# Softmax sums of dense attention inverted on ScalarE, with rows, projections, input and first norm laid out anew

**Trace summary.** The page is one execution under the profiler, slowest core; times in us unless marked ns, Lnnn a source line. Parts: engine busy times, 40 slices in busy tenths (PEclk is TensorE's granted clock), DMA queues, the critical chain, the costliest instruction groups (busy, mean ns, idle before and its releaser), DMA issues.

```text
span 2242.4 us, 30431 instructions; the slowest of 8 cores (2219.9 to 2242.4 us)
## 1 busy us (share of the span) xinstructions
PE 1924.1 (86%) x9153; PEld 814.5 (36%) x9336; DVE 993.4 (44%) x1648; ACT 951.6 (42%) x1137; POOL 579.1 (26%) x615
## 2 busy tenths in 40 slices
PE   6778777777776659989998999999999999899997
PEld 2222222222232234344344344444434434434443
DVE  2544444444446644442542533443444454353522
ACT  0345455544553324713733552452471372464210
POOL 3322222422214123321422431311322131142100
PEclk9889888988888979999999999999999999999998
DMA  8222254622416465788688676456545635633753
GB/s 122 48 47 46 41 84 104 111 40 38 95 61 160 135 175 160 155 188 197 166 186 205 181 182 192 160 160 193 171 131 171 191 127 171 188 117 109 197 151 102
DMA packets 118382, 306.14 MB, mean 137 GB/s; under 512 B 15698, under 2 KB 20562, under 8 KB 115508
## 3 DMA queue, kind: packets, MB, share of 16 engines
q1 hardware_dynamic: 105156, 232.22, 32.9%
q0 software_dynamic: 13072, 71.97, 20.3%
HBM read 325.75 MB, written 67.63 MB: 175 GB/s over the span
## 4 chain that ended last, share of the span: by engine, by line
PE 68%; DVE 13%; issue 7%; ACT 6%; DMA 5%; SPq 0%; POOL 0%; DVEq 0%; ACTq 0%; POOLq 0%
PE PS L845 22%; PE PS L866 10%; PE PS L639 6%; PE PS L755 5%; PE PS L578 4%; PE PS L620 3%; PE PS L743 3%; PE PS L801 3%; PE PS L574 2%; PE PS L816 2%; DMA M<-wfB 2%; PE PS L729 2%; PE PS L706 2%; DVE M L966 2%; PE PS L783 2%
## 5 line engine op out<-in xcount | busy, mean ns | idle before, releaser
L845 PE MATMUL PS<-M 128*128 128x512 bf16 (+1 forms) x2672 | 652.1, 383 | 20.1 <-DMA M<-wfB 9.9
L1193 ACT ACTIVATE M<-PS,DS 128x1024 bf16<-128x1024 f32 (+1 forms) x288 | 298.7, 1066 | 271.0 <-DVE PS L943 215.6
L845 PEld LDWEIGHTS PS<-M 128*128 128x128 bf16 (+1 forms) x2752 | 259.2, 99 | 323.8 <-issue 57.6
L866 PE MATMUL PS<-M 128*128 128x512 bf16 (+1 forms) x1373 | 336.7, 382 | 2.2 <-issue 0.3
L639 PE MATMUL PS<-M 128*128 128x512 bf16 (+3 forms) x623 | 195.1, 415 | 115.9 <-DVE M L966 111.5
L1145 DVE SCALAR_TENSOR_TENSOR M<-PS,COL,M 128x512 bf16<-128x512 f32 (+1 forms) x176 | 131.1, 748 | 367.3 <-PE PS L845 297.1
L1489 POOL TENSOR_TENSOR M<-M,MSK 128x256 bf16<-128x256 bf16 (+1 forms) x152 | 139.0, 914 | 331.7 <-ACT M L1295 331.3
L1295 ACT ACTIVATE M<-PS,LMX 128x1024 bf16<-128x1024 f32 (+3 forms) x152 | 158.7, 1044 | 109.4 <-PE PS L783 107.3
L866 PEld LDWEIGHTS PS<-M 128*128 128x128 bf16 (+1 forms) x1408 | 136.8, 98 | 168.1 <-issue 33.0
L578 PE MATMUL PS<-M 128*128 128x512 bf16 x491 | 159.5, 422 | 22.4 <-DMA M<-xT 19.1
L1473 POOL TENSOR_TENSOR M<-M 128x512 bf16<-128x512 bf16 x64 | 71.3, 1119 | 373.0 <-DVE M L1065 315.7
(11 more groups left out here) (111 smaller groups left out, 2225.3 us busy)
## 6 DMA issues: line engine op xcount, KB each, us to landing
M<-wfB SPq DMA_DIRECT2D x520, 256.0 KB, 3.4
wfB<-wfH POOLq DMA_DIRECT2D x64, 512.0 KB, 7.6
M<-wlB SPq DMA_DIRECT2D x64, 512.0 KB, 4.3
wlB<-wlH POOLq DMA_DIRECT2D x16, 512.0 KB, 7.2
M<-boH POOLq DMA_DIRECT2D x16, 512.0 KB, 11.1
M<-TrigH SPq DMA_DIRECT2D x8, 1024.0 KB, 7.0
x1spill<-M SPq DMA_DIRECT2D x16, 512.0 KB, 2.7
xmid<-M SPq DMA_DIRECT2D x16, 512.0 KB, 5.3
```

The costliest lines, as they stand in the source:

```text
L845: mm = e.matmul(out, w[:, c, 0:rows], v.HN[n % 2][:, c, :], start=c == 0, stop=c == 7)
L866: mm = e.matmul(k.bank(i // 2, i % 2), v.MC[0:rows, kk, 128 * i:128 * i + 128], w[0:rows, kk % 2, :], start=kk == 0, stop=kk == 21)
L1193: e.activation(v.A[:, n % 7, :, lo:512], s[:, :, lo:512], AF.Exp, bias=v.bias[p % 2][:, u.qt:u.qt + 1]).then_inc(*k.s.prob.tick(n))
```

**Timings so far.**

| what | before |
|---|---|
| median of 3 runs | 2243.74 us (2243.03 to 2245.89) |
| profiled execution: its own time, span | 2244.21 us, 2242.4 us |
| spans of the 8 cores | 2219.9 to 2242.4 us |
| busy TensorE / VectorE / ScalarE / GpSimd | 1924.1 / 993.4 / 951.6 / 579.1 us |
| granted TensorE clock, mean of the cores | 0.938 to 0.942 |
| TensorE's first matmul after the load of the input (xT) | 19.1 us |
| dense exponentials, 288 | 298.7 us, mean 1066 ns |

**Reference program.**

```python
q = (x @ Wq).reshape(b, s, h, hd).transpose(0, 2, 1, 3)      # s = 2048, h = 16, hd = 64; k, v alike
scores = jnp.einsum('bhqd,bhkd->bhqk', q, k) * rel_emb[dist]
scores = jnp.where(causal, -jnp.inf, scores)
attn = jax.nn.softmax(scores / np.sqrt(hd), axis=-1)
ctx = jnp.einsum('bhqk,bhkd->bhqd', attn, v)
x = _layernorm(x + ctx @ Wo + bo, axis=-1)
```

**Change tried.** The sums are inverted on ScalarE as exp(-ln(sum)), straight from PSUM, without transposes; VectorE keeps the two multiplications. A row's end takes 3.0 units in the order, where it took 2.4. The projection parts are spread by weights: 1.9 for the units around a row's end, 0.6 for the four after it. The host lays out the input so that each block of 512 tokens is contiguous for each partition. The first norm of a chunk is five tasks at positions of their own (L1S, L1R, L1N, L1A, L1O) instead of three, and the output projection tasks stand at other positions.

```diff
@@ timeline
-            for i in range(3):
-                put(context + (0.1, 0.9, 1.9)[i], "CD", n, i)
-            free = context + 2.4
+            for i in range(2):
+                put(context + 0.1 + i, "CD", n, i)
+            free = context + ROW_GAP              # 3.0
+            for j in range(int(context - D0), int(free - D0)):
+                weight[min(j, NG - 1)] = 1.9
+            for j in range(int(free - D0), int(free - D0) + 4):
+                weight[min(j, NG - 1)] = 0.6
...
+        span = weight[NU * (p - 1):NU * (p - 1) + 33]
+        filled = [sum(span[0:j]) / sum(span) for j in range(34)]
...
-                at = base + 0.55 + 32.0 * i / len(items)
+                share = i / len(items)
+                j = max(j for j in range(33) if filled[j] <= share)
+                at = base + 0.55 + j + (share - filled[j]) / (filled[j + 1] - filled[j])
...
-    put(start + 38.6, "LDS", 0, 15)
-    put(start + 38.7, "AB", 0, 15)
+    put(start + 46.6, "LDS", 0, 15)
+    put(start + 46.7, "AB", 0, 15)
...
-                at = D0 + 7 * NU + 9 + 1.2 * g
+                at = D0 + 7 * NU + 9.5 + 1.0 * g
...
-                at = start + 22.05 + 1.1 * (g - 12)
+                at = start + 22.05 + 1.5 * (g - 12)
             else:
-                at = start + 44 + g - 30
+                at = start + 54 + 2 * (g - 30)
...
-        put(at + 0.9, "L1N", 0, ch)
-        put(at + 1.8, "L1O", 0, ch)
+        put(at + 1.5, "L1R", 0, ch)
+        put(at + 2.3, "L1N", 0, ch)
+        put(at + 3.0, "L1A", 0, ch)
+        put(at + 4.2, "L1O", 0, ch)
@@ vector_dense_context
-    if step == 0:
-        e.wait_ge(*k.s.ctxd.at(n))
-        for h in range(2):
-            sums = slice(64 - 64 * h, 128 - 64 * h)
-            e.transpose(v.TS[sums, :], k.bank(2, h)[sums, :]).then_inc(*k.s.ts.tick("d", p, qt, h))
-    elif step == 1:
-        cols = v.TS.rearrange("p (c j) -> p c j", j=32)[:, :, 0:1]
-        e.wait_ge(*k.s.ts.at("d", p, qt, 1))
-        e.tensor_scalar(cols, cols, 1e-30, None, op0=ALU.max).then_inc(*k.s.rc.tick("d", p, qt, 0))
-        e.wait_ge(*k.s.rc.at("d", p, qt, 0))
-        e.reciprocal(k.RC[:, :], cols.rearrange("p c j -> p (c j)")).then_inc(*k.s.rc.tick("d", p, qt, 1))
-        e.wait_ge(*k.s.rc.at("d", p, qt, 1))
-        e.transpose(v.INV, k.RC[:, :].unsqueeze(2).to_broadcast([128, 16, 32])).then_inc(*k.s.iv.tick("d", p, qt))
-    else:
-        e.wait_ge(*k.s.iv.at("d", p, qt))
-        for h in range(2):
-            own, sums = slice(64 * h, 64 * h + 64), slice(64 - 64 * h, 128 - 64 * h)
+    if step == 0:
+        return
+    for h in range(2):
+        own, sums = slice(64 * h, 64 * h + 64), slice(64 - 64 * h, 128 - 64 * h)
+        e.wait_ge(*k.s.inv.at(n, h))
...
+def scalar_inverse(k, e, v, n):
+    p, qt = n // NU, UNITS[n % NU].qt
+    e.wait_ge(*k.s.ctxd.at(n))
+    for h in range(2):
+        sums = slice(64 - 64 * h, 128 - 64 * h)
+        e.activation(v.TS[sums, :], k.bank(2, h)[sums, :], AF.Ln, bias=v.tiny[sums]).then_inc(*k.s.inv_ln.tick(n, h))
+    for h in range(2):
+        sums = slice(64 - 64 * h, 128 - 64 * h)
+        e.wait_ge(*k.s.inv_ln.at(n, h))
+        e.activation(v.INV[sums, :], v.TS[sums, :], AF.Exp, scale=-1.0).then_inc(*k.s.inv.tick(n, h))
@@ scalar_program
+        elif t.kind == "CD":
+            if t.i == 0:
+                scalar_inverse(k, e, d, t.n)
...
-        elif t.kind == "L1N":
+        elif t.kind == "L1A":
             scalar_first_apply(k, e, v, t.i)
@@ gpsimd_input
-                    in_=xv[:, :, 512 * b:512 * b + 512]).then_inc(*ld.tick())
+                    in_=k.xB[b]).then_inc(*ld.tick())
```

More of the change, by code:

```diff
@@ L136, in prepack @@
         d = dict(sh)
-        d["xT"] = np.ascontiguousarray(x[b].T)
+        d["xB"] = np.ascontiguousarray(x[b].T.reshape(8, 128, 4, 512).transpose(2, 1, 0, 3))
         d["xN"] = np.ascontiguousarray(x[b])
@@ L161 @@
     "init", "nw", "sqd", "rb", "prod", "bias_ln", "bias_e", "biasd", "qraw", "dones",
-    "score", "near", "prob", "tri", "ctxd", "norm",
+    "score", "near", "prob", "tri", "ctxd", "norm", "inv_ln", "inv",
     "op", "opr", "stat1", "rs1_ln", "rs1", "nmr", "ap1",
@@ L256 @@
 D0 = -400
+ROW_GAP = 3.0
 FIRST_LOCAL = D0 + 7 * NU + 21.3
@@ L297, in timeline @@
     context, free = D0, D0
+    weight = [1.0] * NG
     for n in range(NG):
@@ L947, in vector_dense_context @@
 def vector_dense_context(k, e, v, n, step):
+    if step == 0:
+        return
     p, qt = n // NU, UNITS[n % NU].qt
-    if step == 0:
-        e.wait_ge(*k.s.ctxd.at(n))
-        for h in range(2):
-            sums = slice(64 - 64 * h, 128 - 64 * h)
-            e.transpose(v.TS[sums, :], k.bank(2, h)[sums, :]).then_inc(*k.s.ts.tick("d", p, qt, h))
-    elif step == 1:
-        cols = v.TS.rearrange("p (c j) -> p c j", j=32)[:, :, 0:1]
-        e.wait_ge(*k.s.ts.at("d", p, qt, 1))
-        e.tensor_scalar(cols, cols, 1e-30, None, op0=ALU.max).then_inc(*k.s.rc.tick("d", p, qt, 0))
-        e.wait_ge(*k.s.rc.at("d", p, qt, 0))
-        e.reciprocal(k.RC[:, :], cols.rearrange("p c j -> p (c j)")).then_inc(*k.s.rc.tick("d", p, qt, 1))
-        e.wait_ge(*k.s.rc.at("d", p, qt, 1))
-        e.transpose(v.INV, k.RC[:, :].unsqueeze(2).to_broadcast([128, 16, 32])).then_inc(*k.s.iv.tick("d", p, qt))
-    else:
-        e.wait_ge(*k.s.iv.at("d", p, qt))
-        for h in range(2):
-            own, sums = slice(64 * h, 64 * h + 64), slice(64 - 64 * h, 128 - 64 * h)
-            e.tensor_tensor(v.CTX[own, p, 512 * qt:512 * qt + 512], k.bank(2, h)[own, :], v.INV[sums, :],
-                            op=ALU.mult).then_inc(*k.s.norm.tick(p, qt, h))
+    for h in range(2):
+        own, sums = slice(64 * h, 64 * h + 64), slice(64 - 64 * h, 128 - 64 * h)
+        e.wait_ge(*k.s.inv.at(n, h))
+        e.tensor_tensor(v.CTX[own, p, 512 * qt:512 * qt + 512], k.bank(2, h)[own, :], v.INV[sums, :],
+                        op=ALU.mult).then_inc(*k.s.norm.tick(p, qt, h))
 def vector_program(k, e):
@@ L1210, in scalar_program @@
             scalar_prob(k, e, d, t.n)
+        elif t.kind == "CD":
+            if t.i == 0:
+                scalar_inverse(k, e, d, t.n)
         elif t.kind == "BC":
             scalar_root(k, e, d, t.n)
-        elif t.kind == "L1S":
+        elif t.kind == "L1R":
             scalar_first_root(k, e, v, t.i)
-        elif t.kind == "L1N":
+        elif t.kind == "L1A":
             scalar_first_apply(k, e, v, t.i)
@@ L1363, in gpsimd_input @@
 def gpsimd_input(k, e, v):
-    xv = k.xT.rearrange("(a p) t -> p a t", p=128)
     for b, ld in enumerate((k.s.ld_xb0, k.s.ld_xb1, k.s.ld_xb2, k.s.ld_xb3)):
         e.dma_start(out=v.XB[:, :, 512 * b:512 * b + 512],
-                    in_=xv[:, :, 512 * b:512 * b + 512]).then_inc(*ld.tick())
+                    in_=k.xB[b]).then_inc(*ld.tick())
         if b == 0:
@@ L1676, in dram @@
         return nc.dram_tensor(name, shape, dtype, kind=kind).ap()
-    k.xT, k.xN = dram("xT", [DM, S]), dram("xN", [S, DM])
+    k.xB, k.xN = dram("xB", [4, 128, 8, 512]), dram("xN", [S, DM])
     k.wqk = dram("wqk", [8, 128, 2, 8, 128])
```

**After the run.** Change in run time: -4.7%.

| what | before | after |
|---|---|---|
| median | 2243.4 us (2236.6 to 2245.9) | 2137.1 us (2127.8 to 2145.9) |
| ratio to before | | 0.953, 95% interval 0.9484 to 0.9576 |
| profiled execution: time, span | 2244.21, 2242.4 us | 2138.64, 2136.9 us |
| last dense exponential starts | 685.7 us | 577.2 us |
| first feed-forward matmul starts | 830.4 us | 709.9 us |

A forecast was written before the change was run, and what follows sets the result against it. The prediction took TensorE's row-end waits in the dense stage as the bound. Saving 62 us of waits, 12 us by clock and 0 to 3 us elsewhere: 2243.7 less about 74, so 2170 us, 2122 to 2220 in 8 of 10 cases.

The forecast's parts named there:

- The bottleneck: Dense attention stage, row ends: TensorE waits for the context banks, 31 waits, 111.5 us together, 3.6 us each.
- The order as the larger part: Dense row ends: about four more projection parts and one more score unit run before the next row's first context.
- The new wait: Score unit ahead of the next row's context waits for an exponential: 1.6 us where 3.6 was, saving 62 us.
- The chain: Row-end inversion and multiplications, dense stage: last multiplication done near 272.4 instead of 273.06, only 0.7 us shorter.
- three exponentials up to about 268.9: Row end read from the profile: ScalarE finishes these by about 268.9, before the two Ln and two Exp start.
- the four activations: Two Ln and two Exp on ScalarE at each dense row's end: 2.6 us, from 685 ns per 128x512 activation.
- fewer pauses should give back some 0.3 to 0.5 us a row, 12 us: TensorE's clock in the dense stage, read as 0.90 in one stretch, rises with fewer pauses: 12 us saved.
- The side parts: Spread first norm and input layout: 0 to 3 us, as four input blocks still bring the same bytes.
- The feed-forward stage: The stage after dense attention: stays as it is, no change in time.
- The way to the other side: Dense rows: ScalarE's activations delay exponentials 2.6 us in each of 32 rows, adding 20 us, about 2264; slower 0.04.

**Why the prediction was right, and which term was mis-sized.**

The main cause of the gain: at the end of each of the 31 rows that another row follows, TensorE stood still for 3.6 us on average, and after 22 of these pauses its next matmuls ran at half clock (1.01 us for two where 0.59 is full clock). Now it has projection parts and one more score unit to run while the row ends, the end itself is shorter, and the granted clock over 70 to 580 us is 0.94 to 0.95 where it was 0.85 to 0.87. Up to the first feed-forward matmul TensorE's busy time fell by 55.0 us, which is the clock, and its idle time by 65.5, of which 51 are waits of the dense stage (125.3 to 74.3 us). Behind it 15.0 us were lost. That makes 105.5 us, the measured 106 (2243.4 to 2137.1 us, ratio 0.953).

Point by point:

- The bottleneck. The prediction read the 31 waits of 111.5 us for VectorE's last multiplication as what the change acts on. Right: that wait is gone from TensorE's waits.
- The order as the larger part. It said that about four more projection parts and one more score unit ahead of the next row's first context fill the pause. In the rows compared there are eight parts where there were three, and three score units where there were two. With the new order alone, the inversion still on VectorE, the kernel took 2162.7 us, 80 of the 106 us. Without the weights of the projection parts the changed kernel took 2158.9 and 2169.3 us, about 27 more.
- The new wait. It said that this score unit waits for an exponential that now stands behind the inversion. Right: score units wait 56.3 us in 46 waits for exponentials, where they waited 13.8 in 19. It put the remaining wait at 1.6 us a row and the saving at 62 us; the waits left are 74.3 us, 2.4 a row, and the saving is 51. One of those left, 10.2 us, comes from a load of xN that GpSimd waits for, and the prediction had nothing of the kind.
- The chain. It put the chain 0.7 us shorter and so called it the smaller part. It is 1.4 to 1.5 us shorter: from the row's last context matmul to the last multiplication it took 6.0 us on average and takes 4.6, and 4.5 with the new inversion in the old order. The reading started from one row of 4.9 us, among the shortest of the kernel before; in others VectorE had evictions inside the chain. Its "three exponentials up to about 268.9" is misread as well: only the first of the three ends there, and the last ends at 270.98. The new inversion in the old order gave 2174.9 us, 68 us of gain, so the two halves are of similar size. They overlap (80 and 68 make 148, not 106), as they shorten the same pause. The forecast took the four activations as 2.6 us from a 685 ns row of another shape; they took 2.69 (228.44 to 231.13). The Trainium skill, "ScalarE: Activation LUTs", section "What ACT_TABLE_LOAD costs", gives 280 ns + 0.833 ns per element with a pointer bias and 186 ns + 0.833 with immediates, an estimate of 707 and 613 ns for 512 elements; the trace has 682 for the Ln and 628 for the Exp, 25 ns less and 15 ns more.
- The step that failed in size: "fewer pauses should give back some 0.3 to 0.5 us a row, 12 us". The clock gave back 55 us, 1.8 a row. The term was taken from the mean clock of a single stretch, 0.90; over 70 to 580 us it was 0.85. What follows one pause shows the true price; this is TensorE's timeline of the kernel before:

```profile
273.31 1.01 PE L639 MATMUL PS<-M 128*128 128x512 bf16 x2 [3.01 <-DVE M L966]
274.26 0.61 PE L620 MATMUL PS<-M 64*128 64x128 bf16 x6
274.80 1.04 PE L574 MATMUL PS<-M 128*128 128x512 bf16 x2
...
277.33 1.06 PE L639 MATMUL PS<-M 128*128 128x512 bf16 x2
...
279.98 0.59 PE L639 MATMUL PS<-M 128*128 128x512 bf16 x2
```

  Two matmuls take 1.01 to 1.06 us until 278 and 0.59 from 279.98 on. After 3 us of idle time TensorE ran some 6 us at 1.2 GHz and did in them what takes 3 at 2.4: this pause cost as much again as it lasted. That the clock has a price of its own was shown by adding work: eight useless matmuls in each pause of the kernel before, its chain untouched, made it 25 us faster (2217.3 us, ratio 0.9897), and its own dense matmuls took some 43 us less. The Trainium skill, "TensorE: Matmul & The Clock Gate", section "Part 1: The HAM clock gate", says that the clock drops to 1.2 GHz when the engine has been idle. The trace agrees for 22 of the 31 pauses; after the other nine the next two matmuls took less, 0.59 us after one of 3.71.
- The side parts. Put at 0 to 3 us. With the input, the first norm and the output projection's places put back, the kernel took 2143.0 us, ratio 0.9566 against 0.953, intervals overlapping: no effect that these runs can tell, 6 us by the medians. The input's first block still comes at 17.9 us where it came at 19.1.
- The feed-forward stage. "Stays as it is" was wrong by 15.0 us, a term put at nothing: its first weights now come too late, by 15.2 us on the slowest core. It starts 120.5 us sooner than before, which is the likely reason and was not tried. A fall of waits ahead of it that was not forecast either (the local scores' waits for their exponentials, 20.6 to 7.4 us) makes up for most of it.
- The way to the other side, ScalarE holding up the rows, came in part: TensorE's score units wait 42.5 us more for exponentials than before. It did not add to the old wait, which is gone, as ScalarE's Ln and Exp mostly fall where it was idle (4.82 us ahead of the next row's first exponential in one row; 271.0 us ahead of all dense exponentials before, 105.4 after). Its price of 20 us is not worked out in the prediction: 2.6 us in each of 32 rows are 83 us.

The range was wide enough to hold an error of 33 us. The saving of waits was over-estimated by 11 us and the clock under-estimated by 43; the two terms that were not forecast, some 14.5 us less idle time ahead of the feed-forward stage and 15.0 us more behind it, cancelled by luck.

Left open: the new order with the old inversion is 26 us slower than the change. Some 20 us of that show as clock (the busy time of the same matmuls) and some 10 as waits. With six useless matmuls in each pause that kernel took 2152.0 and 2153.2 us at a clock of 0.95 to 0.97, still 15 us above the change, but those matmuls took 48.5 us themselves, so the run cannot tell what the 15 us are. Whether the waits come from VectorE's time or the chain's length is not settled.

**What to carry to other kernels.**

Where TensorE pauses for a chain of other engines again and again, price the pause with what the clock does behind it: look at the duration of the matmuls after it, not at the mean clock. Giving TensorE independent work that is already in the program, by its place in the order, was worth about as much as shortening the chain (80 and 68 us), and the two do not add up. Read the chain in several rows, as a single one can be the shortest. When a stage gets faster, look at what was just in time: the next stage's weights, and a load that an engine in order waits for in the middle of the stage.

**What the runs showed of the hardware.**

- Work without use made the kernel faster: 248 matmuls of 128x512, put into pauses of 3.6 us, took 25 us off 2242, with the granted clock over 70 to 580 us at 0.93 to 0.95 where it was 0.85 to 0.87.
- The length of a pause alone does not tell what follows. In the kernel with the new inversion in the old order a pause of 2.50 us was followed by matmuls at full clock, one of 2.76 by two matmuls in 1.01 us. In the kernel before, one of 3.01 us was followed by some 6 us at 1.2 GHz, and yet one of 3.71 by two matmuls in 0.59 us:

```profile
312.26 0.59 PE L639 MATMUL PS<-M 128*128 128x512 bf16 x2 [3.71 <-DVE M L966]
```
